# Decoder layer on one core: cross scores from three f32r products, regrouped cross loop and a new order of the end

### What is the reference?

```python
# xattn: B=2, S=256, L=512, H=16 heads, D_C=64
q_hk = (hidden_q @ Wq.T).reshape(b, s, H, K)
q_big = einsum('bshk,hkq->bshq', q_hk, w_kc_q)
kv_rope = kv_c * cos[None] + _rotate_half(kv_c) * sin[None]
q_r = einsum('bshq,hqr->bhsr', q_big, W_qr)
k_r = einsum('bld,hdr->bhlr', kv_rope, W_kr)
scores = einsum('bhsr,bhlr->bhsl', q_r, k_r)
attn = softmax(scores, axis=-1)
ctx_c = einsum('bhsl,bld->bhsd', attn, kv_rope)
ctx_lat = einsum('bhsd,hkd->bshk', ctx_c, w_kc_kv)
out = ctx_lat.reshape(b, s, H * K) @ Wo.T
# then: x = layernorm(x + out), the experts with their shared one, and layernorm(x + moe)
```

### What does the change do?

- The context and the queries are kept as two f32r tiles each: a high part (the copy out of PSUM, by ACT) and a low part (PSUM less the high part, by DVE). A score is the sum of three f32r products, high·high, high·low and low·high, instead of one f32 product.
- Both tiles of a unit get their scores at the head of the unit, and `xpv` of unit n-2 moves from the unit's end to between the two turned tiles.
- The copy of the context sums out of PSUM (`context_out`) moves from ACT to DVE.
- The division on POOL is a `tensor_tensor` with a broadcast operand in place of a `tensor_scalar`; the last unit's second tile is divided on DVE.
- At the end the loop is unrolled: out projection, turning and values of the last units are interleaved, the norm of batch 1 and its routing come before the experts of batch 0, the turning of the scaled rows is spread among the experts, and experts 4 to 7 of each batch are scaled on POOL.

```diff
-        kvT = sb("kvT", [P, 2 * LK])
+        kvT_hi = sb("kvT_hi", [P, 2 * LK], F32R)
+        kvT_lo = sb("kvT_lo", [P, 2 * LK], F32R)
-        Qx = sb("Qx", [P, NQ, SEQ], scope=late)
+        Qhi = sb("Qhi", [P, NQ, SEQ], F32R, scope=late)
+        Qlo = sb("Qlo", [P, NQ, SEQ], F32R, scope=late)
...
 # POOL
                 for hh in range(2):
-                    g.tensor_scalar(Pq[:, n % 2, qt, hh, :], Pq[:, n % 2, qt, hh, :], xrcp[:, n % 2, qt, hh:hh + 1], None,
-                                    ALU.mult).then_inc(xnorm_sb, 1)
+                    g.tensor_tensor(Pq[:, n % 2, qt, hh, :], Pq[:, n % 2, qt, hh, :],
+                                    xrcp[:, n % 2, qt, hh:hh + 1].broadcast_to([P, LK]), ALU.mult).then_inc(xnorm_sb, 1)
+            def scaled(b, e):
+                pool.wait_ge(route[b], 8)
+                if b == 1:
+                    pool.wait_ge(xeT_ps, e + 1)
+                for u in range(2):
+                    ins = g.tensor_tensor(xs[:, e, u, :], x2[:, 2 * b + u, :],
+                                          gsc[:, 3, 2 * b + u, e:e + 1].broadcast_to([P, D]), ALU.mult)
+                ins.then_inc(xs_pool, 1)
...
-                normalised(n, 1)
+                if n < NUNIT - 1:
+                    normalised(n, 1)
+            for e in range(4, NE):
+                scaled(0, e)
             reciprocal_root(1, 2)
             reciprocal_root(1, 3)
+            for e in range(4, NE):
+                scaled(1, e)
...
 # PE
-                for hh in range(2):
-                    rows = slice(DC * hh, DC * hh + DC)
-                    mm = pe.matmul(bank(2 * qt + hh), Qx[rows, s, qt * P:(qt + 1) * P], kvT[rows, b * LK:(b + 1) * LK],
-                                   start=True, stop=True, tile_position=(DC * hh, 0))
+                terms = ((Qhi, kvT_hi), (Qhi, kvT_lo), (Qlo, kvT_hi))
+                for i, (q, k) in enumerate(terms):
+                    for hh in range(2):
+                        rows = slice(DC * hh, DC * hh + DC)
+                        mm = pe.matmul(bank(2 * qt + hh), q[rows, s, qt * P:(qt + 1) * P], k[rows, b * LK:(b + 1) * LK],
+                                       start=(i == 0), stop=(i == 2), tile_position=(DC * hh, 0))
...
-            for n in range(NUNIT + 2):
+            for n in range(NUNIT):
                 for r in range(4):
-                    if n < NUNIT and r % 2 == 0:
-                        xscores(n, r // 2)
...
-                    if 1 <= n <= NUNIT and r in (1, 3):
+                    if r == 0:
+                        xscores(n, 0)
+                        xscores(n, 1)
+                    if n >= 1 and r in (1, 3):
                         for hh in range(2):
                             probs_T(n - 1, r // 2, hh)
-                    if r == 1 and n + 2 < NUNIT:
+                    if n >= 2 and r == 2:
+                        xpv(n - 2)
+                    if r == 3 and n + 2 < NUNIT:
                         query(n + 2)
...
+            both_proj(0)
+            xpv(NUNIT - 2)
+            for hh in range(2):
+                probs_T(NUNIT - 1, 0, hh)
+            both_proj(1)
+            for hh in range(2):
+                probs_T(NUNIT - 1, 1, hh)
+            both_proj(2)
+            xpv(NUNIT - 1)
+            for t in (2, 3):
+                for p in range(3, NPAIR):
+                    out_proj(t, p)
+            scaled_T(0, 0)
+            scaled_T(0, 1)
+            normed_T(1, x2, 2, 0)
             up(0)
-            out_proj(2, 7)
-            out_proj(3, 7)
+            normed_T(1, x2, 3, 1)
+            scaled_T(0, 2)
+            gate_scores(1, bank(0))
             up(1)
             up(2)
+            scaled_T(0, 3)
+            scaled_T(0, 4)
             down(0)
             up(3)
-            normed_T(1, x2, 2, 0)
-            normed_T(1, x2, 3, 1)
+            scaled_T(0, 5)
             down(1)
             up(4)
+            scaled_T(0, 6)
             down(2)
-            gate_scores(1, bank(0))
+            scaled_T(0, 7)
...
 # DVE
+                if r in (7, 9):
+                    v.tensor_tensor(kvT_lo[:, cols], ps[:, 7, :], kvT_hi[:, cols].bitcast(F32), ALU.subtract).then_inc(kvlo_sb, 1)
+            def query_lo(n):
+                dve.wait_ge(xq_sb, n + 1)
+                v.tensor_tensor(Qlo[:, n % NQ, :], ps[:, query_bank(n), 0:SEQ], Qhi[:, n % NQ, :].bitcast(F32),
+                                ALU.subtract).then_inc(xqlo_sb, 1)
+            def context_out(n):
+                b, p = n // NPAIR, n % NPAIR
+                dve.wait_ge(xpv_done, n + 1)
+                v.tensor_copy(ctxn[:, p, b * SEQ:(b + 1) * SEQ], ps[:, 6, 0:SEQ]).then_inc(ctxn_sb, 1)
...
-            hidden(0)
             for t in (2, 3):
                 norm_stats(1, t, ps[:, t - 2, 0:D], x1)
-            for t in (2, 3):
                 norm_apply(1, t, x2)
-            for q in range(1, 5):
+            routing(1)
+            hidden(0)
+            hidden(1)
+            scaled(1, 0)
+            scaled(1, 1)
+            hidden(2)
+            scaled(1, 2)
+            scaled(1, 3)
+            for q in range(3, NE + 1):
                 hidden(q)
-            routing(1)
```

More of the change, by code:

```diff
@@ L193, in decoder_layer @@
         kvT_sb = sem("kvT_sb")
+        kvlo_sb = sem("kvlo_sb")
         xbo = sem("xbo")
@@ L205, in decoder_layer @@
         xq_sb = sem("xq_sb")
+        xqlo_sb = sem("xqlo_sb")
         xs_ps = sem("xs_ps")
@@ L222, in decoder_layer @@
         xs_sb = sem("xs_sb")
+        xs_pool = sem("xs_pool")
+        xlast_sb = sem("xlast_sb")
         xeT_ps = sem("xeT_ps")
@@ L474, in maxima_T @@
                 if i in (3, 4):
-                    pe.wait_ge(kvT_sb, i - 2)
+                    pe.wait_ge(kvlo_sb, i - 2)
                 if i == 7:
@@ L635, in query @@
                 if n >= 2:
-                    pe.wait_ge(xq_sb, n)
-                if n >= 5:
-                    pe.wait_ge(ctxn_sb, n - 4)
+                    pe.wait_ge(xqlo_sb, n)
+                if n >= 4:
+                    pe.wait_ge(ctxn_sb, n - 3)
                 for c in range(2):
@@ L647, in xscores @@
                     pe.wait_ge(xq_sb, n + 1)
+                    pe.wait_ge(xqlo_sb, n + 1)
                 if n == 0 and qt == 0:
@@ L650, in xscores @@
                     pe.wait_ge(kvT_sb, 2)
+                    pe.wait_ge(kvlo_sb, 2)
                 if n == 0 and qt == 1:
@@ L669, in probs_T @@
                     pe.wait_ge((xT_act, xT_dve)[hh], 2 * n + qt)
-                pe.wait_ge(xnorm_sb, 4 * n + 2 * qt + hh + 1)
+                if n == NUNIT - 1 and qt == 1:
+                    pe.wait_ge(xlast_sb, hh + 1)
+                else:
+                    pe.wait_ge(xnorm_sb, 4 * n + 2 * qt + hh + 1)
                 for kc in range(NKC):
@@ L679, in xpv @@
                 pe.wait_ge(xT_dve, 2 * n + 2)
-                pe.wait_ge(xq_sb, min(NUNIT, n + 5))
+                pe.wait_ge(xqlo_sb, min(NUNIT, n + 4))
                 if n >= 1:
@@ L724, in scaled_T @@
                     pe.wait_ge(xe_sb, q - 1)
-                pe.wait_ge(xs_sb, q + 1)
+                if e < 4:
+                    pe.wait_ge(xs_sb, 4 * b + e + 1)
+                else:
+                    pe.wait_ge(xs_pool, 4 * b + e - 3)
                 o = ps[:, scaled_bank(q), 0:SEQ].bitcast(BF16)
@@ L815, in _, with both_proj @@
                         gate_scores(0, ps[:, 7, 0:SEQ])
[L816 to L824, removed]
+            def both_proj(p):
+                out_proj(2, p)
+                out_proj(3, p)
+            both_proj(0)
[13 more added lines that the diff above has]
+            normed_T(1, x2, 2, 0)
             up(0)
-            out_proj(2, 7)
-            out_proj(3, 7)
+            normed_T(1, x2, 3, 1)
+            scaled_T(0, 2)
+            gate_scores(1, bank(0))
             up(1)
             up(2)
+            scaled_T(0, 3)
+            scaled_T(0, 4)
             down(0)
             up(3)
-            normed_T(1, x2, 2, 0)
-            normed_T(1, x2, 3, 1)
+            scaled_T(0, 5)
             down(1)
             up(4)
+            scaled_T(0, 6)
             down(2)
-            gate_scores(1, bank(0))
+            scaled_T(0, 7)
             for q in range(5, NE + 2):
@@ L907, in context_T @@
                 cols = slice(b * LK, (b + 1) * LK)
-                a.activation(kvT[:, cols], ps[:, 7, :], ACT.Copy).then_inc(kvT_sb, 1)
+                a.activation(kvT_hi[:, cols], ps[:, 7, :], ACT.Copy).then_inc(kvT_sb, 1)
             def normed_T(k, dst, t, bank_no):
@@ L930, in query_out @@
                 act.wait_ge(q_ps, n + 1)
-                a.activation(Qx[:, n % NQ, :], ps[:, query_bank(n), 0:SEQ], ACT.Copy).then_inc(xq_sb, 1)
+                a.activation(Qhi[:, n % NQ, :], ps[:, query_bank(n), 0:SEQ], ACT.Copy).then_inc(xq_sb, 1)
             def xexp(n, qt):
@@ L973, in _ @@
             query_out(1)
-            for n in range(NUNIT + 1):
+            for n in range(NUNIT):
```

(71 more changed lines are left out.)

### What did one profiled run look like?

How to read it: one execution, slowest core, us unless ns; L and a number is a source line. 1 busy time by engine, 2 the same in 40 slices (tenths; PEclk the granted TensorE clock), 3 DMA queues, 4 the chain that set the end, 5 groups by cost and what they waited for, 6 DMA issues and landing times.

```text
span 251.5 us, 4621 instructions
## 1 busy us (share of the span) xinstructions
PE 236.8 (94%) x1735; PEld 153.5 (61%) x1735; DVE 142.5 (57%) x252; ACT 131.8 (52%) x306; POOL 138.4 (55%) x134
## 2 busy tenths in 40 slices
PE   7999999999999989999999999999999989887880
PEld 3766767666766446566655655766665467566760
DVE  2285465466563556647645665443677684146874
ACT  2513554544154455566667666553585731667470
POOL 4486910011121499979989988666697890020202
PEclk9999999999999999999999999999999999999997
DMA  7999500000001670000000000000000000000011
GB/s 242 416 409 403 204 0 3 0 3 1 3 1 59 113 147 0 3 0 0 3 0 1 3 0 3 0 0 0 3 1 0 1 3 0 3 0 0 3 42 43
DMA packets 4341, 13.28 MB, mean 53 GB/s; under 512 B 480, under 2 KB 992, under 8 KB 4192
## 3 DMA queue, kind: packets, MB, share of 16 engines
q1 hardware_dynamic: 3888, 10.90, 11.3%
q0 software_dynamic: 288, 1.57, 3.4%
q10 hardware_dynamic: 144, 0.52, 0.5%
HBM read 14.04 MB, written 0.52 MB: 58 GB/s over the span
## 4 chain that ended last, share of the span: by engine, by line
PE 79%; DVE 8%; POOL 5%; ACT 4%; issue 3%; POOLq 0%; ACTq 0%
PE ps L657 11%; PE ps L672 11%; PE ps L685 10%; PE ps L445 6%; PE ps L699 6%; PE ps L640 5%; POOL Pq L355 4%; PE ps L405 3%; PE ps L551 3%; PE ps L493 3%; PE ps L514 3%; PE ps L592 2%; PE ps L460 2%; PE ps L541 2%; PE ps L501 2%
## 5 line engine op out<-in xcount | busy, mean ns | idle before, releaser
L355 POOL TENSOR_SCALAR Pq<-Pq,xrcp 128x512 f32<-128x512 f32 x64 | 99.6, 1572 | 16.8 <-DVE xrcp L1141 16.4
L1127 DVE TENSOR_REDUCE xmneg<-ps 128x2 f32<-128x1024 f32 x32 | 39.0, 1220 | 17.0 <-PE ps L657 16.7
L939 ACT ACTIVATE Pq<-ps,xmneg 128x512 f32<-128x512 f32 x64 | 43.4, 684 | 9.5 <-DVE xmneg L1127 8.0
L672 PEld LDWEIGHTS ps<-f_sb,Pq 128*128 128x128 f32 x256 | 28.0, 141 | 21.6 <-issue 19.9
L948 ACT ACTIVATE probs<-ps 128x512 f32<-128x512 f32 x32 | 19.1, 598 | 37.8 <-PE ps L672 37.8
L672 PE MATMUL ps<-f_sb,Pq 128*128 128x128 f32 x256 | 35.1, 278 | 1.8 <-POOL Pq L355 1.8
L657 PE MATMUL ps<-kvT,Qx 64*128 64x512 f32 x128 | 36.1, 641 | 0.0
L685 PE MATMUL ps<-probs,kv_dup 128*64 128x256 f32 x256 | 31.2, 385 | 0.0
L324 POOL TENSOR_TENSOR CN<-CT,rcp 128x256 f32<-128x256 f32 x8 | 5.8, 730 | 43.9 <-DVE rcp L1070 36.5
L883 ACT ACTIVATE probs<-ps 128x1024 f32<-128x1024 f32 x16 | 16.4, 1025 | 21.3 <-PE ps L460 21.3
L1136 DVE COPY probs<-ps 128x512 f32<-128x512 f32 x32 | 21.9, 684 | 9.1 <-PE ps L672 9.0
(11 more groups left out here) (119 smaller groups left out, 351.4 us busy)
## 6 DMA issues: line engine op xcount, KB each, us to landing
wu_sb<-in_wu SPq DMA_DIRECT2D x4, 640.0 KB, 11.3
wm_sb<-in_wm SPq DMA_DIRECT2D x4, 512.0 KB, 12.9
wb_sb<-in_wb SPq DMA_DIRECT2D x4, 384.0 KB, 10.2
wa_sb<-in_wa SPq DMA_DIRECT2D x4, 256.0 KB, 9.7
w13T<-in_w POOLq DMA_DIRECT2D x1, 1024.0 KB, 8.1
f_sb<-in_f ACTq DMA_DIRECT2D x1, 512.0 KB, 4.6
kvb_sb<-in_kvb SPq DMA_DIRECT2D x1, 512.0 KB, 7.6
x_nat<-in_x_rows SPq DMA_DIRECT2D x1, 512.0 KB, 15.7
```

The source lines that it names most:

```text
L355: g.tensor_scalar(Pq[:, n % 2, qt, hh, :], Pq[:, n % 2, qt, hh, :], xrcp[:, n % 2, qt, hh:hh + 1], None, ALU.mult).then_inc(xnorm_sb, 1)
L672: mm = pe.transpose(ps[:, 4 + hh, kc * P:(kc + 1) * P], Pq[:, n % 2, qt, hh, kc * P:(kc + 1) * P], ident)
L939: a.activation(Pq[:, n % 2, qt, hh, :], ps[:, 2 * qt + hh, :], ACT.Exp, bias=xmneg[:, n % 2, qt, hh:hh + 1], accum_out=xsums[:, n % 2, qt, ...
L1127: v.tensor_reduce(xmneg[:, n % 2, qt, :], ps[:, 2 * qt:2 * qt + 2, :], AX.X, ALU.max, negate=True).then_inc(xmax_sb, 1)
```

### What were the times without the change?

| | before |
|---|---|
| median of the runs | 252.91 us (252.87 to 265.26) |
| the profiled execution: its own time | 253.19 us |
| the profiled execution: its span | 251.5 us |
| mean granted TensorE clock | 0.994 |
| PE busy | 236.8 us (94%) |
| DVE / ACT / POOL busy | 142.5 / 131.8 / 138.4 us |
| chain that ended last | PE 79%, DVE 8%, POOL 5%, ACT 4%, issue 3% |

### Did it help?

The kernel now needs 2.8% less time.

The changed kernel takes 246.5 us, 0.972 of before (95% interval 0.969 to 0.976): faster by 6.7 us (246.2 against 252.9 us), where 15 had been forecast.

What follows compares the result with a forecast made beforehand. The prediction took PE to bound the cross loop. From 252.9 us it took off 12 for the loop and 2.5 for the end net of costs, giving 238 us, range 232 to 244.

Steps and rivals of the forecast that it cites:

- main mechanism: Cross loop: three f32r terms take about 0.65 to 0.7 us for a tile's scores instead of 1.06, shortening PE's unit.
- PE bounds the cross loop: Cross loop: PE's groups stand end to end, a unit taking about 7.0 us, 2.1 of it scores.
- some 0.8 us less in a unit, and 16 units give 12 to 13 us: Cross loop: scores at 0.65 to 0.7 us a tile instead of 1.06; nearly all the gain kept, 12 us.
- The pace: Cross loop scores: f32r likeliest streams like bf16, 0.24 us per 512-column product, with the two row groups still overlapping.
- POOL as the next bound: Cross loop: four POOL divisions of 1.572 us make 6.3 against PE's 6.2; as tensor_tensor 5.1 in all.
- The estimate of 1.264 us for the new form: POOL in the cross loop: each division as a tensor_tensor of the same size should take 1.264 us.
- should recover 2 to 4 us: Behind the cross loop: PE idles 3.8 of 28 us up to 232 us; the new order recovers 2 to 4.
- The costs ahead of the loop: Two subtractions in self attention, together with slower scaling on POOL, were to take back about 1 us.
- The other side: Cross loop: f32r at half bf16's pace, scores 1.3 us or more, loop 7 us longer, about 257 us; slower 0.08.

### Why was the prediction wrong in size though its main mechanism held?

**What made the kernel faster.** PE bounds the cross loop, as the prediction had it, and the change takes 0.52 us of PE time off a unit of 6.91. With f32 scores put back into the new kernel a unit took 6.71 us and the whole 0.988 of before, against 6.39 us and 0.972: 0.32 us of a unit are of the f32r products and 0.20 of putting the scores of both tiles together. With the three products put alone into the old order a plain unit took 6.58 us, 0.33 less than before, so the two parts add up. Leaving out one of the three products took another 0.48 us off a plain unit, just the time of the products left out, so nothing else bounded it; in five of the 15 intervals between units that did not come out, and there something else is close behind PE.

**The step that failed: "some 0.8 us less in a unit, and 16 units give 12 to 13 us".** It measured 0.52 us in a plain unit, and with 0.64 for the first two intervals together and a loss of 0.66 at the last one the loop up to unit 15 gave 6.3 us, and unit 15's own scores 0.5 more. The pace was read rightly (a pair of f32r products every 0.23 us, 0.70 us for three). But 0.65 to 0.7 us of bare streaming was set against 1.06 us, which is the whole way from a tile's scores to the next group of PE, with about 0.2 us in which nothing streams. That part stays with f32r: with the products put alone into the old order a tile took 0.90 us, not 0.70. Per unit that is 2 x 0.2 us too much; the grouping of both tiles' scores, for which the prediction had no term, gave 0.2 of it back: 2 x (1.06 - 0.70) - 0.4 + 0.2 = 0.52.

The Trainium skill, FP8 and Floating Point Precision, section TensorE Precision Notes, has true FP32 as four passes through the array and a reduced form that reads the 4-byte value and truncates it to FP22. The traces agree in the order: two tiles took 1.91 us with one f32 product each and 1.59 with three f32r products each. If an f32r product is one such pass, an estimate by that page, three quarters of the 1.91 would be 1.43. The measurement is above that by the fixed part, and because a pair of f32r products takes 0.23 us where an eighth of 1.91 - 0.2 is 0.21; it is the measurement that counts.

**POOL as the next bound.** The forecast was that the lighter division was needed, 6.3 us for four against PE's 6.2. With the old form put back into the new kernel the plain unit stayed at 6.39 us and the ratio at 0.974: at the unit that came out it hardly mattered yet, though that trace lost 2.2 us at one place early in the loop to a wait for POOL. The estimate of 1.264 us for the new form was too high; it took 1.046.

**The end, "should recover 2 to 4 us", less 1 for costs.** From unit 15's scores on the trace is 1.9 us shorter, 0.5 of which is unit 15's own scores. PE's idle time behind that point, which the new order was to cut, fell only from 12.1 to 11.5 us. What the prediction did not see is a new wait that the change brought: DVE scales the rows of experts 0 and 1 just ahead of the maxima of unit 15, for 3.27 us, and PE idles 1.8 us behind it. With that scaling moved behind the loop the way to the shared expert was 2.1 us shorter and the kernel took 0.961 of before. Unit 14 to 15, too, is 0.66 us longer than before: in the trace PE waits 1.00 us there for a copy that DVE makes only behind the routing of batch 0 and the row maxima of both tiles. No run moved these, so that this is the cause is read from the trace and not tested, and no run puts the old end alone back.

**The costs ahead of the loop.** About 1 us was set down in part for two subtractions in self attention. The traces show none: the shift of 0.8 us is complete at 7.3 us, before them, and with the same subtractions in the old order the loop began 0.2 us earlier than in the kernel before.

**The other side.** f32r at half of bf16's pace would have made the kernel slower; the pace was 0.23 us for 512 columns, that of bf16.

In sum, in the traces: loop -6.3, end -1.9, start +0.8 by chance; by the medians of the runs -6.7. Some of the difference is a lower mean clock (0.985 to 0.987 instead of 0.997) in about half of the executions of the new kernel, 247.3 us against 245.8 in one series. The traces of the three variants with the same end (f32 scores, two products, the old division) show a fall of the clock among the experts; that it is the same one here is inferred, since neither trace of the changed kernel has one there.

### What carries over to other kernels?

Where a new form of an operation is priced from its streaming rate, take the time of the old one in the same way, or take both from start to start with the fixed part in: here 0.2 us per group, twice a unit, took away about half of the 0.8 us expected, and merging two groups was worth 0.2 us a unit by itself. Count what an engine that is off the critical path owes to the next step before putting work ahead of it: four small DVE operations in front of a row maximum cost 2.1 us. And when the rest gets shorter, look at the idle stretches of PE that are left, since the clock fell behind one of them in some traces here.

### What did the runs show of the hardware?

- Two row groups of 64 rows take f32r products of 512 columns side by side, a pair every 0.23 us; the first pair of a group takes 0.34 us.
- On POOL a tensor_tensor whose second operand is a broadcast column took 1046 ns for 128x512 in f32, one with two full operands 1264 (in self attention), and a tensor_scalar 1572.
- DVE's tensor_scalar of 128x256 from f32 to bf16 took 0.28 us with POOL idle and 0.82 us while POOL divided. The Trainium skill, GPSIMD Engine Reference, section Specifications, says that POOL's SBUF interfaces are shared with VectorE, with contention for VectorE instructions that run in a two-port mode or have two SBUF inputs. The two durations agree with contention; that the scaling runs in such a mode no trace shows.
- After a pause of PE of 2.6 us at the start of the experts the granted clock fell to 0.50 (1.2 GHz) for about 3 us in the trace with f32 scores, and after the same pause (2.6 us) it stayed at 1.00 in the trace of the changed kernel. With one of the three products left out, the loop up to unit 15 was 4.7 us shorter and the part behind it 2.7 us longer, with the grant at 0.86 and 0.83 over two stretches of 10 us in it.
